# Attention with experts on one core: q and k columns in stack order, stores from 128 partitions, loads to 48

**Profiler page.** How to read it: one execution, slowest core, us unless ns; L and a number is a source line. 1 busy time by engine, 2 the same in 40 slices (tenths; PEclk the granted TensorE clock), 3 DMA queues, 4 the chain that set the end, 5 groups by cost and what they waited for, 6 DMA issues and landing times.

```text
span 2045.8 us, 36636 instructions
## 1 busy us (share of the span) xinstructions
PE 1808.4 (88%) x11912; PEld 1552.9 (76%) x11912; DVE 1536.8 (75%) x4747; ACT 1058.7 (52%) x2212; POOL 582.9 (28%) x647
## 2 busy tenths in 40 slices
PE   2588888988888885389999999999999999999994
PEld 1477676766676674378888888888888888888884
DVE  2699888898998885467776787776888766777654
ACT  1587777777777772434443445443444433444322
POOL 5344454555444533222120211211121110111000
PEclk9788989898889986689999999999999999999996
DMA  4999999999999972435353545535465443545315
GB/s 125 157 182 180 174 203 165 177 170 174 193 175 174 194 95 92 161 131 173 118 191 104 186 164 184 193 126 173 138 234 190 156 138 118 207 140 195 96 59 180
DMA packets 230124, 326.55 MB, mean 160 GB/s; under 512 B 17840, under 2 KB 182832, under 8 KB 227888
## 3 DMA queue, kind: packets, MB, share of 16 engines
q1 hardware_dynamic: 229936, 324.22, 64.7%
HBM read 231.88 MB, written 92.27 MB: 158 GB/s over the span
## 4 chain that ended last, share of the span: by engine, by line
PE 56%; DMA 1%; SPq 1%; POOL 1%; DVE 1%; ACT 0%; issue 0%; DVEq 0%; ACTq 0%
PE e_y L940 6%; PE e_y L939 6%; PE e_y L938 6%; PE e_g L921 6%; PE e_g L922 6%; PE e_g L923 6%; PE e_u L921 6%; PE e_u L923 6%; PE e_u L922 6%; PE e_beside L958 2%; PE e_beside L980 2%; POOL e_xlo L1113 1%; SPq L861 0%; PE e_beside L965 0%; DMA y<-e_cy 0%
## 5 line engine op out<-in xcount | busy, mean ns | idle before, releaser
L1086 ACT ACTIVATE e_hh<-e_g 128x512 f32<-128x512 f32 x256 | 153.1, 598 | 533.7 <-PE e_g L923 533.7
L501 ACT ACTIVATE a_prob<-a_negs,a_negmax 128x128 f32<-128x128 f32 x1024 | 326.2, 391 | 135.0 <-DVE a_negmax L573 133.2
L1263 DVE TENSOR_TENSOR e_hh<-e_u,e_hh 128x512 f32<-128x512 f32 x256 | 176.8, 691 | 288.3 <-PE e_u L923 287.5
L1107 POOL TENSOR_TENSOR e_xr<-e_xf,e_xr 128x256 fp32r<-128x256 f32 x128 | 108.8, 879 | 645.3 <-ACT e_xr L1009 645.3
L939 PE MATMUL e_y<-e_wlo,e_hhi 128*128 128x256 f32 x1024 | 289.7, 283 | 0.0
L940 PE MATMUL e_y<-e_whi,e_hlo 128*128 128x256 f32 x1024 | 289.5, 283 | 0.0
L938 PE MATMUL e_y<-e_whi,e_hhi 128*128 128x256 f32 x1024 | 288.5, 282 | 0.6 <-DVE e_hlo L1269 0.6
L1177 DVE TENSOR_TENSOR e_wlo<-e_stage,e_whi 128x1024 fp32r<-128x1024 f32 x192 | 242.9, 1266 | 3.6 <-ACT e_whi L1003 3.5
L401 PE MATMUL a_score<-a_kb,a_qs 128*128 128x256 f32 x512 | 163.7, 404 | 91.2 <-DVE a_negmax L573 64.5
L573 DVE CUSTOM_DVE_ANT_0 a_negs<-a_score,a_far 128x128 f32<-128x128 f32 x1024 | 234.1, 284 | 0.6 <-issue 0.5
L1003 ACT ACTIVATE e_whi<-e_stage 128x1024 fp32r<-128x1024 f32 x192 | 202.0, 1053 | 39.1 <-DMA e_stage<-wu 39.1
(11 more groups left out here) (140 smaller groups left out, 3829.0 us busy)
## 6 DMA issues: line engine op xcount, KB each, us to landing
e_stage<-wg SPq DMA_DIRECT2D x64, 512.0 KB, 6.2
e_stage<-wu SPq DMA_DIRECT2D x64, 512.0 KB, 5.2
e_stage<-wd SPq DMA_DIRECT2D x64, 512.0 KB, 5.4
a_qs<-q_scratch SPq DMA_DIRECT2D x192, 128.0 KB, 8.3
a_kb<-k_scratch SPq DMA_DIRECT2D x192, 128.0 KB, 8.9
k_scratch<-a_kx SPq DMA_DIRECT2D x32, 512.0 KB, 10.3
q_scratch<-a_qx SPq DMA_DIRECT2D x32, 512.0 KB, 6.8
rows_in<-e_gx SPq DMA_DIRECT2D x16, 1024.0 KB, 3.8
```

Of the source, the lines that this page charges most:

```text
L501: end = nc.scalar.activation(prob[:, u % 4, h, :], negs[:, u % 2, h, :], ACT.Exp, scale=-1.0, bias=negmax[:, u % 2, h:h + 1])
```

**Timings so far.**

| | before |
|---|---|
| median of 3 executions | 2048.34 us (2044.5 to 2055.86) |
| the profiled execution's own time | 2047.52 us |
| span of its trace | 2045.8 us |
| busy, TensorE / VectorE / ScalarE / GpSimd | 88% / 75% / 52% / 28% |
| granted TensorE clock, mean | 0.931 |
| DMA packets, bytes | 230124, 326.55 MB |
| loads of qs | 192 of 128 KB, median 8.3 us from issue to landing |
| loads of kb | 192 of 128 KB, median 8.9 us |
| stores of kx | 32 of 512 KB, median 10.3 us |
| stores of qx | 32 of 512 KB, median 6.8 us |

**Task.**

```python
def _L0_xattn_ref(x, y, mask, Wq, bq, Wk, bk, Wv, bv, Wo, bo):
    q = x @ Wq.T + bq
    k = y @ Wk.T + bk
    v = y @ Wv.T + bv
    # each reshaped to (B, S, H=16, HEAD=16)
    score = jnp.einsum('bqhd,bkhd->bhqk', q, k) / np.sqrt(HEAD)
    score = score + (1.0 - mask[:, None, :, :]) * -1000000000.0
    attn = jax.nn.softmax(score, axis=-1)
    out = jnp.einsum('bhqk,bkhd->bqhd', attn, v).reshape(B, Sq, D)
    return out @ Wo.T + bo

x = x + jnp.tanh(g_xattn[0]) * _L0_xattn_ref(_layernorm(x), ctx_1024, mask, ...)
x = x + jnp.tanh(g_ffn[0]) * _L0_ffn_ref(_layernorm(x), gate_w, w_gate, w_up, w_down)
```

**Modification.** The columns of the q and k weights, and their biases, are put in another order on the host, so that partition e*64 + d*4 + j of a projected chunk holds feature d of head (j, e) and not j*32 + e*16 + d. The scratch has a place for each of the three parts of a stack. Each part is now stored by a DMA of its own, from 128 partitions (256 KB); the hi part, which stands twice in a stack, is stored twice. A load then covers the 48 partitions of a stack for one chunk and one e (192 KB): 8 loads for a half in place of 12. The tiles in SBUF, the matmuls and the order of all other work stay as they are.

```diff
--- before.py
+++ after.py
@@ -221,8 +221,9 @@
         mask_v = a["mask"].rearrange("(g b) q k -> g q b k", b=GB)
         x2_v = x2_dram.rearrange("(g b) p d -> g p b d", b=GB)
         xln_v = xln_dram.rearrange("(g b) p d -> g p b d", b=GB)
-        heads_v = {"q": q_dram.rearrange("g x c (j e d) t -> g x e d (c j) t", e=2, d=DH),
-                   "k": k_dram.rearrange("g x c (j e d) t -> g x e d (c j) t", e=2, d=DH)}
+
+        write_v = {n: dram.rearrange("g c e n d j t -> g c n e (d j) t") for n, dram in (("q", q_dram), ("k", k_dram))}
+        read_v = {n: dram.rearrange("g c e n d j t -> g c e (n d) j t") for n, dram in (("q", q_dram), ("k", k_dram))}
 
         STACK = {"q": (0, 1, 0), "k": (0, 0, 1)}
 
@@ -270,17 +271,16 @@
             sp.dma_start(bo[:], a["bo"].partition_broadcast(P)).then_inc(const_loaded, 16)
 
             def spread_half(g, half):
-                sp.wait_ge(q_stored, 32 * (g + 1))
-                sp.wait_ge(k_stored, 32 * (g + 1))
+                sp.wait_ge(q_stored, 96 * (g + 1))
+                sp.wait_ge(k_stored, 96 * (g + 1))
                 if g:
                     sp.wait_ge(score_full, (g - 1) * U + (half + 1) * U // 2)
                 t = slice(half * 2 * S, (half + 1) * 2 * S)
-                for e in range(2):
-                    for n in range(3):
-                        rows = slice(e * 64 + n * DH, e * 64 + (n + 1) * DH)
-                        sp.dma_start(raw(qs[half][rows]).rearrange("d c j t -> d (c j) t"), heads_v["q"][g % 2, STACK["q"][n], e][:, :, t]).then_inc(spread[half], 16)
-                        sp.dma_start(raw(kb[half][rows, :, :, e, :]).rearrange("d c j t -> d (c j) t"), heads_v["k"][g % 2, STACK["k"][n], e][:, :, t]
-                                     ).then_inc(spread[half], 16)
+                for ch in range(DC):
+                    for e in range(2):
+                        rows = slice(e * 64, e * 64 + 3 * DH)
+                        sp.dma_start(raw(qs[half][rows, ch]), read_v["q"][g % 2, ch, e][:, :, t]).then_inc(spread[half], 16)
+                        sp.dma_start(raw(kb[half][rows, ch, :, e, :]), read_v["k"][g % 2, ch, e][:, :, t]).then_inc(spread[half], 16)
 
             def step(r, s, n):
                 if s == 0:
@@ -301,14 +301,15 @@
                     if r > 2:
                         sp.wait_ge(x2_ready, (r - 2) * 2)
                     sp.dma_start(x_res[:], x_v[r - 2]).then_inc(xres_loaded, 16)
-                for name, at, dram, tile, split, stored in (("k", 4, k_dram, kx, k_split, k_stored), ("q", 6, q_dram, qx, q_split, q_stored)):
+                for name, at, tile, split, stored in (("k", 4, kx, k_split, k_stored), ("q", 6, qx, q_split, q_stored)):
                     if s in (at, at + 1) and 0 <= r < G:
                         i = s - at
                         if r >= 2:
                             for half in range(2):
-                                sp.wait_ge(spread[half], 16 * 12 * (r - 1))
+                                sp.wait_ge(spread[half], 16 * 8 * (r - 1))
                         sp.wait_ge(split, r * 2 + i + 1)
-                        sp.dma_start(dram[r % 2, :, i].rearrange("x p t -> p x t"), raw(tile[:, i])).then_inc(stored, 16)
+                        for n, x in enumerate(STACK[name]):
+                            sp.dma_start(write_v[name][r % 2, i, n], raw(tile[:, i, x])).then_inc(stored, 16)
                 if s == 9 and 0 <= r < G:
                     spread_half(r, 0)
                 if s == 12 and 0 <= r - 2 < G:
@@ -393,7 +394,7 @@
                 g, b, m = u // U, u % U // UB, u % UB
                 half, ch, t = b // 2, m // 2, slice((b % 2) * S, (b % 2 + 1) * S)
                 if u % (U // 2) == 0:
-                    pe.wait_ge(spread[half], 16 * 12 * (g + 1))
+                    pe.wait_ge(spread[half], 16 * 8 * (g + 1))
                 if u >= 2:
                     pe.wait_ge(negs_ready, u - 1)
                 for i in range(2):
@@ -518,12 +519,12 @@
                 if kind == "k":
                     act.wait_ge(k_full, g * 2 + i + 1)
                     if g:
-                        act.wait_ge(k_stored, 32 * g)
+                        act.wait_ge(k_stored, 96 * g)
                     nc.scalar.activation(kx[:, i, 0, :], ps[:], ACT.Identity, bias=bqk[:, 1, i:i + 1]).then_inc(khi_ready, 1)
                 if kind == "q":
                     act.wait_ge(q_full, g * 2 + i + 1)
                     if g:
-                        act.wait_ge(q_stored, 32 * g)
+                        act.wait_ge(q_stored, 96 * g)
                     nc.scalar.activation(qx[:, i, 0, :], ps[:], ACT.Identity, bias=bqk[:, 0, i:i + 1]).then_inc(qhi_ready, 1)
                 if kind == "oT":
                     act.wait_ge(oT_full, g * 2 + i + 1)
@@ -1287,8 +1288,8 @@
 def program(nc, a, y_dram):
     x2_dram = nc.dram_tensor("x2_scratch", [B, S, D], F32, kind="Internal").ap()
     xln_dram = nc.dram_tensor("xln_scratch", [B, S, D], F32, kind="Internal").ap()
-    q_dram = nc.dram_tensor("q_scratch", [2, 2, DC, P, T], F32, kind="Internal").ap()
-    k_dram = nc.dram_tensor("k_scratch", [2, 2, DC, P, T], F32, kind="Internal").ap()
+    q_dram = nc.dram_tensor("q_scratch", [2, DC, 2, 3, DH, 4, T], F32, kind="Internal").ap()
+    k_dram = nc.dram_tensor("k_scratch", [2, DC, 2, 3, DH, 4, T], F32, kind="Internal").ap()
     rows_in = nc.dram_tensor("rows_in", [G, P, E * DC * GB * K], F32, kind="Internal").ap()
     rows_out = nc.dram_tensor("rows_out", [B, E, K, D], F32, kind="Internal").ap()
     with ExitStack() as ctx:
@@ -1305,10 +1306,11 @@
     from concourse.bass_utils import run_bass_kernel_spmd
 
     n = np.asarray
+    by_pair = np.arange(D).reshape(DC, 4, 2, DH).transpose(0, 2, 3, 1).reshape(D)
     arrays = {
         "x": n(x), "ctxT": n(ctx_1024).reshape(B * S, D).T, "mask": n(mask_BxSxS2_ff1), "g_xattn": n(g_xattn), "g_ffn": n(g_ffn),
-        "wqT": n(L0_xattn_Wq).T, "wkT": n(L0_xattn_Wk).T, "wvT": n(L0_xattn_Wv).T, "woT": n(L0_xattn_Wo).T,
-        "bq": n(L0_xattn_bq), "bk": n(L0_xattn_bk), "bv": n(L0_xattn_bv), "bo": n(L0_xattn_bo),
+        "wqT": n(L0_xattn_Wq).T[:, by_pair], "wkT": n(L0_xattn_Wk).T[:, by_pair], "wvT": n(L0_xattn_Wv).T, "woT": n(L0_xattn_Wo).T,
+        "bq": n(L0_xattn_bq)[by_pair], "bk": n(L0_xattn_bk)[by_pair], "bv": n(L0_xattn_bv), "bo": n(L0_xattn_bo),
         "gateT": n(L0_ffn_gate_w).T,
         "wg": n(L0_ffn_w_gate).reshape(E, 2, 512, DC, P).transpose(0, 1, 4, 3, 2).reshape(E, 2, P, 1024),
         "wu": n(L0_ffn_w_up).reshape(E, 2, 512, DC, P).transpose(0, 1, 4, 3, 2).reshape(E, 2, P, 1024),
```

**Estimate beforehand.** VectorE was taken to set the attention stage's pace, with 30 us of waits on loads as ceiling. Gains of 6, 5 and 7 us less 2 for stores made 16 us, from 2048 to 2032 us, range 2018 to 2046.

**Effect.** The kernel now needs 35.4% more time.

The changed kernel takes 2773.27 us (median of 4, 2768.35 to 2779.07), beside 2047.41 us for the kernel before: a ratio of 1.3537, with a 95% interval of 1.3485 to 1.3589. The forecast was 2032 us.

A forecast was written before the change was run, and what follows sets the result against it.

The forecast's parts named there:

- the price of the stores: Attention stage: the hi part stored twice adds 1 MB a group, 2.6 us at about 400 GB/s, ahead of the first half's loads.
- the sum: Whole kernel: 6 us off first fill, 5 off second group's start, 7 off later waits, 2 back for stores: 16 us.
- The way to the other side: Loads stay at 120 GB/s, 1 KB pieces the brake: 2.6 us later per group's half, 40 us, about 2085 us; slower 0.08.
- 2048 us and 40: Time before, plus 40 us over sixteen groups if loads stay at 120 GB/s; the prediction gave about 2085 us.
- the highest rate from 449 to 460 us: Twelve loads of 16 partitions each in flight: the prediction read 95 to 164 GB/s there.
- the brake: Loads of qs and kb: 16 partitions hold them back; with 48, about 200 to 250 GB/s, a half in 7 to 8 us, not 14.
- The ceiling: Attention stage: VectorE's waits for scores, 22.5 us up to 110 us and 7.7 us to 770, cap the gain at 30 us.
- 18 from faster loads: Attention stage: 6 us off the first fill, 5 off the second group's start, 7 off the later waits.
- The first fill: Start of the attention stage: 6 us off through faster loads, 2 us back for its longer stores.

**Why the prediction was wrong.**

**The main cause of the outcome.** The changed kernel takes 2773.27 us in place of 2047.41 because each of its stores runs on 2 of the 16 DMA engines: 51 GB/s at a DMA share of 0.13, where the stores before ran at 349 to 418 GB/s. Splitting each of the changed kernel's stores into two of 64 partitions, so that the slowest dim of the destination has 64 entries and not 2, brought the whole to 2039.51 us, with the same bytes, places and loads. The cause also works alone: the kernel before, with nothing but its stores sent to a destination whose slowest dim has 2 entries, took 2565.81 us (one execution), and 2248.06 us with 4 entries, at 103 GB/s and a share of 0.27.

**How it reaches the end of the kernel.** The loads of q and k wait for all stores of their group, and the scores wait for the loads. From the first store to the first load it was 15.0 us and became 66.4 us. A group before took 45.1 us, of which VectorE worked about 40 (590.94 of 660 us): there was room for a few us, and not for 51. So the groups take 89.6 us, and VectorE waits 741.5 us for scores in all.

**The step that failed: the price of the stores.** The prediction put the price of the extra stores at "1 MB more a group, at about 400 GB/s 2.6 us". It took the rate from the stores of the kernel before and applied it to stores of another shape, and it charged only the added bytes, as if the bytes already there kept their rate. Rate and size were both wrong: all 3.1 MB of a group now went at 51 GB/s, 61 us, where the prediction counted 2.6 us more a group and let 2 us of it in all reach the sum. What should have been read stands in the program: the destination was `"x p t -> p x t"`, with 128 rows outermost, and became `"g c e n d j t -> g c n e (d j) t"` with one n picked, which leaves e, 2 entries, outermost. The words "a store from 128 partitions" were taken for the shape of the transfer, and only the side in SBUF has it.

**The way to the other side that was named was not the one that came.** The prediction gave 2085 us if the loads stayed at 120 GB/s because pieces of 1 KB and not partitions held them back. The loads were never the trouble, and no rival held a drop of the stores' own rate; with it missing, slower got a chance of 8%, and the range ended at 2046 us. Two small slips change nothing here: 2048 us and 40 are 2088, and the highest rate from 449 to 460 us is 146 GB/s, the 164 standing just behind.

**What held: wider loads pay, on narrower terms.** The prediction took 16 partitions as the brake of the loads and expected 200 to 250 GB/s at 48. Measured were 113 GB/s to 16 partitions and 159 GB/s to 48, in the same 1 KB pieces and with every DMA engine busy in both, while a store from 128 partitions in 1 KB pieces reached 374 GB/s. The brake was rightly named, and its release over-estimated. The Trainium skill, on the page "SBUF — State Buffer", section "Door 1: The DMA port swizzle (why `[64,N]` ≈ `[32,N]`)", gives 104 GB/s for partitions 0 to 15 and 196 GB/s for 0 to 63, measured at 1 MiB; the 113 GB/s, of several loads of 128 KB in flight, is near the first, and no run here has loads to 64.

**The ceiling held, but not the way to the gain.** The prediction said that at most 30 us of VectorE's waits hung on these loads, and forecast 16 us of gain out of them: 18 from faster loads, less 2 for longer stores. With each store split in two the changed kernel gained 7.5 us (2046.96 to 2039.51), and VectorE's wait for scores was 29.9 us in all, 30.2 before: next to nothing came out of the waits. What did shrink is VectorE's busy time, from 1536.8 to 1529.5 us, and 6.8 us of that is one group of 128 instructions (a_on) that the change leaves as it was. Fewer of them were long, 20 and not 35, and each long one overlaps an instruction of GpSimd. Why fewer fell so wasn't tested, and each trace is one execution. So how the wide loads come to make the kernel faster stays open, and a gain of the forecast sign says little for the sum behind it.

**What the stores cost when all engines carry them.** The kernel before with a store for each part, 12 a group and 1 MB more, took 2054.58 us, 7.6 us more than without, where the sum had 2. The changed kernel with its stores split is 15.1 us faster than that one. The two differ in the loads, in the form of the stores and in the long instructions just named, so the 15.1 us can't be set against the 18 us of the sum.

**The first fill went the other way.** By the sum it was to end 4 us sooner: 6 off for faster loads, 2 back for longer stores. With the stores split, the first score started at 64.7 us, before it was 60.9. From the first load to the first score it took 12.6 us and not 16.4, so the loads gave 3.8 us of the 6. From the first store to the first load it took 17.1 us and not 8.8, so the stores took 8.3 us and not 2: in the first group nothing hides them, and from 64 partitions they ran at 204 GB/s. As 12 stores from 128 partitions (the kernel before with a store for each part) they ran at 381 GB/s and took 9.7 us, 0.9 more than before, within the 2. From 110 to 770 us VectorE's wait for scores went from 7.7 to 4.7 us, 3 us and not 7.

**What to carry to other kernels.**

Before costing a transfer, write out both of its access patterns with their strides, merge what can be merged, and look at the slowest dim of each: where the destination's was 2, the transfers here had the rate and the busy share of 2 of 16 DMA engines, whether the other side had 64 partitions or 128. A rate read from a row belongs to the shape of that row. And in the trace after, a DMA share of 0.13 or 0.27 beside a full queue of transfers is the mark of it: what mended it here was to split the transfer along the small dim, at twice the number of issues, for all of the 726 us. It has a price, 204 GB/s where a store from 128 partitions runs at 381. And before a gain is put down to the waits that were to shrink, see in the trace that they did.

**What the runs showed of the hardware.**

- The rate goes with the slowest dim of the destination when that is small, about 26 GB/s for each of its entries: 2 entries 51 GB/s at a share of 0.13, 4 entries 103 GB/s at 0.27. The source had 64 partitions in the first and 128 in the second, and 128 in the changed kernel, again at 51 GB/s.
- Narrow stores hold the queue that issues them. The median store of qx took 5.0 us on SyncE's queue in the changed kernel (0.36 us before, for 512 KB), about as long as its 256 KB need at 51 GB/s, so all that stands behind it in the queue is late too: the mask of a group was waited for up to 69.8 us, 24.8 before.
- Stores from 64 partitions, 128 KB each, one behind the other and alone under way, ran at 204 GB/s with a DMA share of 0.95; stores from 128 partitions, 256 KB each, at 381 GB/s with 1.03.
- Loads of 1 KB pieces to 16 partitions keep all 16 DMA engines busy (a share of 1.17) at only 113 GB/s. A busy share near 1 says that the engines have work, and not that they move what they could: up to 374 GB/s went through them in 1 KB pieces under a store from 128 partitions.
- One group of VectorE's instructions (a_on, 128x128, from a_osum and a_rinv) took 293 ns at the median and up to 1.3 us; in the kernel before and in the changed kernel with its stores split all those over 400 ns overlap an instruction of GpSimd, and their number, 35 or 20 of 128, made 6.8 us of busy time.
